# Two-layer graph attention on one core: loads, layer-0 results and first pair's h in another order at both ends

## The chip, the core and the metric

The kernel runs on one core of a Trainium2 chip. A core has five engines with queues of their own: PE (TensorE, matrix multiplication), DVE (VectorE), ACT (ScalarE), POOL (GpSimd) and SP (SyncE, which issues the DMAs here). They are held together by semaphores only. The metric is the device time of one execution in microseconds (us); lower is better.

## What is computed

32 independent graphs of 256 nodes with 256 features go through two layers of masked attention with a residual sum and a layer norm. Cut to what matters:

```python
def layer(x, adj, Wq, Wk, Wv, Wo, bo, gamma, beta):
    sc = einsum('bld,bmd->blm', x @ Wq, x @ Wk) / sqrt(256)
    sc = where(adj == 0, -inf, sc)          # a row without any neighbour: all scores 0
    out = softmax(sc) @ (x @ Wv)
    return layer_norm(x + out @ Wo + bo) * gamma + beta
x = layer(x, adj, *layer0); x = layer(x, adj, *layer1)
```

Both layers use the same `adj`. All of it is float32.

## The kernel before

Work is cut into 64 **items**, one for each (layer, graph). `item_order` sets their order: items 0 to 7 are layer 0 of graphs 0 to 7, items 8 and 9 are layer 1 of graphs 0 and 1, then come groups of four, two of layer 0 and two of layer 1 (items 10 to 57), and items 58 to 63 are layer 1 of graphs 26 to 31. Every engine runs the same loop of 64 **slots**, and in slot k does one step for each of several items. Weights are folded: A = Wq Wkᵀ gives h = A x, and C = Wv Wo. Scores and values of an item come from one row of 12 matmuls, against h and C side by side. To keep float32 accuracy every operand is split in a high and a low half (`xt_hi` by ACT, `xt_lo` by POOL; `hc_hi` by ACT, `hc_lo` by DVE; `v_hi`, `pt_hi` by ACT, `v_lo` by DVE, `pt_lo` by DVE or POOL), and each product is three matmuls.

In slot k, PE transposes the probabilities of item k-2 (`turn`), projects the next h (`project_next`), does scores and values of item k into `ps_sv` and multiplies the probabilities of item k-2 with its values (`average`). The h of items 10 to 61 is projected in pairs, two items in each row of matmuls, one half of the output features in each of two slots; `ps_h` is one bank, so each projection waits until DVE has read the one before it (`hc_lo`). For items of `BY_BLOCKS` (even slots 8 to 56) the probabilities are transposed by DVE in 32x32 blocks (`p_blocks`), through DRAM (`p_bounce`), with POOL making `pt_lo`.

DVE in slot k: `residual` of item k-3 (softmax scale and residual sum), `invert`, `pt_lo`, `blocks_of_mid`, `make_mask` (int32 adjacency to a bfloat16 mask, layer-0 items alone), `low_half_of_h`, `mask_scores` for both halves of the rows with `variance` between them, `centre`, `p_blocks`, `v_lo`. ACT does the softmax exponential (`prob`) after each `mask_scores`, then `v_hi`.

The layer-0 result of item j takes this way: `residual` in slot j+3 (`y_slot`), `normalise` on ACT in slot j+4, `add_beta` on POOL in slot j+4 (`beta_slot`) after `bias_of_x`, `blocks_of_mid` on DVE in slot j+5 (`block_slot`; it transposes into `blocks`), the write `bounce` to DRAM by SP in the same slot, the read back `xt_mid` (four DMAs) in slot `max(block_slot, slot of the layer-1 item - 7)`, then `xt_hi` and `xt_lo` of the layer-1 item. The items 54 and 55 (`BEFORE_LAST_X`) and those after 59 (`prompt`) have a shorter way: `add_beta` is first on POOL, and blocks are made in slot j+4.

`next_x(k)` says which items' x is split in slot k: k+2 up to slot 6, then [9], [10, 11], [12, 13] in slots 7 to 9, then k+4; `x_first` says whether this stands at the start of the slot or after the squares. Before the loop SP issues the loads of weights, x, x transposed (`xt_in`, four buffers) and adjacency of graphs 0 to 3; the x of graph b+4 is loaded within slot b, once `xt_lo` of graph b is done. All DMAs are in SP's one queue of instructions, and a wait in it holds all that stand behind.

Of the kernel before, what the change touches and what calls it, by code (L numbers as in the profile page):

```python
# [62 lines left out]
def gnn_two_layers(nc, x, x_t, adj, weights, out):  # L63
# [67 lines left out]
    def block_slot(j):  # L131

        return beta_slot(j) if prompt(j) else beta_slot(j) + 1
# [51 lines left out]
    with ExitStack() as ctx:  # L185
# [172 lines left out]
        def _(sp):  # L358
# [41 lines left out]
            load_vectors(1)  # L400

            def slot(k):
# [24 lines left out]
                for mid in mid_read(k):  # L427
                    sp.wait_ge(bounced[mid.b4], mid.round * DMA + DMA)
                    if mid.b >= 2:
                        wait_items(sp, xt_lo_done, item(POS[1, mid.b - 2]))  # L430
                    for b in range(QUADS):
                        sp.dma_start(xt_mid[mid.b2][b * QUAD:(b + 1) * QUAD], bounce_out[mid.b4][b]
# [716 lines left out]
```

## Time and profile before

| | us |
|---|---|
| three runs | 409.53, 410.52, 410.76 |
| median | 410.52 |
| the profiled execution | 409.53, of which the span is 407.7 |
| PE busy | 389.1 (95%) |
| DVE busy | 343.9 (84%) |
| POOL busy | 321.3 (79%) |
| ACT busy | 318.2 (78%) |
| granted TensorE clock, mean | 0.992 |

Busy time says how full an engine is over the whole span. What a change in one slot is worth has to be read from the slot, with the start times of its instructions: who was ready, and who came last. Scores of slot k start on PE at 39.16 (k = 4), 45.21, 51.26, 57.31, 64.67, 70.68, 79.50 (k = 10), 85.47, 91.82 and 98.80 (k = 13). From there a group of four slots takes 23.04 us, and slot 31 starts its scores at 203.12 and slot 32 at 208.66; at the end, slots 58 to 63 start theirs at 363.03, 369.38, 374.32, 381.82, 388.77 and 393.39.

### The profile page before, as it was taken

To read this page: it belongs to the slowest core of one execution; us is meant where nothing else is said; L and a number is where in the kernel's file an instruction comes from. 1 tells how busy PE (TensorE), PEld (TensorE's weight loads), DVE (VectorE), ACT (ScalarE), POOL (GpSimd) and SP (SyncE) were. 2 spreads that over 40 slices of the span, in tenths; PEclk is the share of its full clock that TensorE was granted. 3 is DMA by queue.
4 is the path that set the end of the run, shared out by engine and by line. 5 is a ranking of instruction groups with operands and counts; after the bars stand their busy time and mean duration, and the time that the engine had idled before them with its cause. 6 is when DMAs were issued, how large, how long until landed. Compare 5 with 4: busy or idle time off the path is not lost. (4 is left out here: it accounts for less than half of the span.)

```text
span 407.7 us, 8347 instructions
## 1 busy us (share of the span) xinstructions
PE 389.1 (95%) x2206; PEld 339.8 (83%) x2206; DVE 343.9 (84%) x1229; ACT 318.2 (78%) x963; POOL 321.3 (79%) x286
## 2 busy tenths in 40 slices
PE   7989998899999999999999999999999999979992
PEld 7978997687888888888888888888888888868891
DVE  1548999798898979999898988899898998859897
ACT  3457768769988887879888897889888887858783
POOL 0636677788989888998989898998989898666682
PEclk9999999999999999999999999999999999989998
DMA  8983146455555646565656555566555352422122
GB/s 244 330 257 126 41 149 208 153 155 189 187 190 179 207 137 199 168 187 192 186 177 207 187 185 149 176 194 198 179 183 182 105 165 74 136 80 91 51 80 78
DMA packets 78975, 66.88 MB, mean 164 GB/s; under 512 B 6864, under 2 KB 71632, under 8 KB 78928
## 3 DMA queue, kind: packets, MB, share of 16 engines
q1 hardware_dynamic: 78928, 66.35, 51.6%
q8 instruction: 18, 0.29, 0.4%
q14 instruction: 29, 0.24, 0.2%
HBM read 42.99 MB, written 23.33 MB: 163 GB/s over the span
## 5 line engine op out<-in xcount | busy, mean ns | idle before, releaser
L777 ACT ACTIVATE prob<-ps_sv,neg_max 128x256 f32<-128x256 f32 x128 | 60.7, 474 | 53.7 <-DVE neg_max L886 53.6
L585 PE MATMUL ps_sv<-hc_hi,xt_lo 128*128 128x512 f32 x252 | 99.2, 394 | 0.0
L585 PE MATMUL ps_sv<-hc_lo,xt_hi 128*128 128x512 f32 x252 | 98.3, 390 | 0.0
L585 PE MATMUL ps_sv<-hc_hi,xt_hi 128*128 128x512 f32 x252 | 98.2, 390 | 0.0
L886 DVE CUSTOM_DVE_ANT_0 ps_sv<-ps_sv,mask 128x256 f32<-128x256 f32 x128 | 54.4, 426 | 17.2 <-PE ps_sv L585 17.0
L1039 POOL TENSOR_TENSOR xt_lo<-xt_in,xt_hi 128x512 fp32r<-128x512 f32 x31 | 40.4, 1303 | 32.1 <-ACT xt_hi L700 31.9
L738 ACT ACTIVATE normal<-centred,rstd 128x256 f32<-128x256 f32 x124 | 56.4, 509 | 5.6 <-POOL rstd L1083 5.6
L1036 POOL TENSOR_TENSOR xt_lo<-xt_mid,xt_hi 128x512 fp32r<-128x512 f32 x32 | 41.9, 1310 | 20.8 <-ACT xt_hi L696 20.8
L585 PEld LDWEIGHTS ps_sv<-hc_hi,xt_hi 128*128 128x128 f32 x252 | 47.4, 188 | 10.1
L585 PEld LDWEIGHTS ps_sv<-hc_hi,xt_lo 128*128 128x128 f32 x252 | 47.5, 189 | 9.8
L835 DVE TENSOR_TENSOR v_lo<-ps_sv,v_hi 128x512 fp32r<-128x512 f32 x64 | 43.2, 675 | 14.7 <-ACT v_hi L784 14.7
L585 PEld LDWEIGHTS ps_sv<-hc_lo,xt_hi 128*128 128x128 f32 x252 | 47.5, 189 | 9.7
L1083 POOL TENSOR_TENSOR rstd<-var_eps,minus_half 128x2 f32<-128x2 f32 x64 | 45.6, 714 | 6.7 <-DVE var_eps L852 6.7
L784 ACT ACTIVATE v_hi<-ps_sv 128x256 fp32r<-128x256 f32 x128 | 48.5, 379 | 0.0
L527 PE MATMUL ps_h<-xt_hi,a_lo 128*128 128x512 f32 x104 | 43.9, 422 | 4.6 <-POOL xt_lo L1036 2.4
L835 DVE TENSOR_TENSOR hc_lo<-ps_h,hc_hi 128x512 fp32r<-128x512 f32 x62 | 41.9, 675 | 6.7 <-ACT hc_hi L689 5.6
L1077 POOL TENSOR_TENSOR x_bias<-x_in,bo 128x512 f32<-128x512 f32 x32 | 42.0, 1314 | 5.4 <-DVE ps_xt L900 2.7
L1066 POOL TENSOR_TENSOR x_out<-normal,beta 128x512 f32<-128x512 f32 x30 | 38.8, 1296 | 3.5 <-ACT normal L738 3.5
L527 PE MATMUL ps_h<-xt_lo,a_hi 128*128 128x512 f32 x104 | 41.5, 399 | 0.0
L527 PE MATMUL ps_h<-xt_hi,a_hi 128*128 128x512 f32 x104 | 41.3, 397 | 0.0
L475 PE MATMUL ps_o<-v_hi,pt_lo 128*128 128x256 f32 x128 | 36.8, 287 | 2.2 <-DVE pt_lo L835 1.2
L689 ACT ACTIVATE hc_hi<-ps_h 128x512 fp32r<-128x512 f32 x62 | 36.8, 593 | 2.5 <-PE ps_h L475 1.5
(157 smaller groups left out, 1127.4 us busy)
## 6 DMA issues: line engine op xcount, KB each, us to landing
xt_in<-in_x_t_dram SPq DMA_DIRECT2D x32, 256.0 KB, 3.2
adj_in<-in_adj_dram SPq DMA_DIRECT2D x32, 256.0 KB, 4.1
x_in<-in_x_dram SPq DMA_DIRECT2D x32, 256.0 KB, 3.9
bounce<-blocks SPq DMA_DIRECT2D x32, 256.0 KB, 3.1
xt_mid<-bounce SPq DMA_DIRECT2D x128, 64.0 KB, 2.1
out_dram<-x_out SPq DMA_DIRECT2D x30, 256.0 KB, 2.4
p_bounce<-p_blocks SPq DMA_DIRECT2D x25, 256.0 KB, 2.1
w_WvT<-p_bounce SPq DMA_DIRECT2D x52, 64.0 KB, 2.0
```

Of the source, the lines that this page charges most:

```text
L527: last = nc.tensor.matmul(ps_h[:], a[it.layer][:, f, rows], xt[:, first:first + 2, f, :], start=(i == 0), stop=(i == len(terms) - 1))
L585: last = nc.tensor.matmul(ps_sv[it.n2][:, c, :, :], u[:, f, rows], h_and_c(w, k, f), start=(i == 0), stop=(i == len(terms) - 1))
L738: last = nc.scalar.activation(normal[it.n2][:, c, :], centred[it.n2][:, c, :], ACT.Identity, scale=rstd[it.n2][:, c:c + 1])
L777: last = nc.scalar.activation(prob[it.n2][:, c, :], ps_sv[it.n2][:, c, 0, :], ACT.Exp, scale=-1.0, bias=neg_max[it.n2][:, c:c + 1], accum_ ...
L784: last = nc.scalar.activation(v_hi[it.n3][:, c, :], ps_sv[it.n2][:, c, 1, :], ACT.Copy)
L835: nc.vector.tensor_tensor(dst, src, hi.bitcast(F32), ALU.subtract).then_inc(done, 1)
L886: nc.vector.tensor_tensor_reduce(out=ps_sv[it.n2][:, c, 0, :], in0=ps_sv[it.n2][:, c, 0, :], in1=mask[it.mask][:, c, :], scale=1.0, scalar ...
L1036: nc.gpsimd.tensor_tensor(by_block(xt_lo[it.n8]), of_blocks(xt_mid[it.b2]), by_block(xt_hi[it.n8]).bitcast(F32), ALU.subtract).then_inc(xt ...
L1039: nc.gpsimd.tensor_tensor(xt_lo[it.n8][:], xt_in[it.b4][:], xt_hi[it.n8][:].bitcast(F32), ALU.subtract).then_inc(xt_lo_done, 1)
L1066: nc.gpsimd.tensor_tensor(x_out[it.b2][:], normal[it.n2][:], per_row(beta[1]), ALU.add).then_inc(out_done, 1)
L1077: nc.gpsimd.tensor_tensor(x_bias[it.n3][:], src[:], per_row(bo[it.layer]), ALU.add).then_inc(x_bias_done, 1)
L1083: nc.gpsimd.tensor_tensor(rstd[it.n2][:], var_eps[it.n2][:], minus_half[:], ALU.pow).then_inc(rstd_done, 1)
```

## The change

It moves instructions and adds none. In parts:

- **A. Loads at the start.** The x transposed of graphs 4 and 5 is issued among the loads ahead of the loop, behind the adjacency of graph 2 and of graph 3.
- **B. Layer-0 results of items 0 to 7** (`EARLY`): `add_beta` stands before `bias_of_x`, and `blocks_of_mid`, `bounce` and so the read are a slot sooner (slot j+4, the slot of `add_beta`).
- **C. Slots 0 to 9**: h's two halves are made ahead of the rest on ACT and right after `residual` on DVE; the first pair's h (items 10 and 11) is projected in the middle of slot 8 and at the start of slot 9, not at the start and in the middle of slot 9; x of items 9 to 12 is split a slot sooner; `combine_weights(1, 1)` and `split_c(1)` stand after the scores of slot 3.
- **D. All slots**: `make_mask` is before `blocks_of_mid` on DVE (before, it was behind it), and `bounce` is ahead of the loads of x and adjacency in SP's slot.
- **E. Items 50 and 51** (`BEFORE_LAST_PAIR`, graphs 28 and 29): blocks a slot sooner, after `centre`; the reads stand in slots 55 and 56 ahead of `p_bounce`.
- **F. Item 63**: its x is split at the start of slot 61 on ACT and POOL.

The core of the diff (the same edits on SP, ACT and PE for `split_c`, `combine_weights` and the pair are left out):

```diff
+    BEFORE_LAST_PAIR = (POS[0, B - 4], POS[0, B - 3])
+    EARLY = range(8)
...
     def block_slot(j):
 
-        return beta_slot(j) if prompt(j) else beta_slot(j) + 1
+        quick = j in EARLY or j in BEFORE_LAST_PAIR or prompt(j)
+        return beta_slot(j) if quick else beta_slot(j) + 1
+
+    def beta_first(j):
+
+        return j in EARLY or j in BEFORE_LAST_PAIR or prompt(j)
 
     def mid_blocks(k):
 
         return [it for it in at(block_slot, k) if it.layer == 0]
 
+    def read_slot(j):
+
+        if j in BEFORE_LAST_PAIR:
+            return block_slot(j) + 1
+        return max(block_slot(j), POS[1, ORDER[j][1]] - 7)
+
     def mid_read(k):
 
-        return [it for it in at(lambda j: max(block_slot(j), POS[1, ORDER[j][1]] - 7), k) if it.layer == 0]
...
         if k < first:
-            return ([first - 1], [first, first + 1], [first + 2, first + 3])[k - first + 3]
+            return ([first - 1, first], [first + 1, first + 2], [first + 3])[k - first + 3]
         if k + 4 in PAIRED:
             return [k + 4]
         return [k + 2] if PAIRED.stop <= k + 2 < ITEMS else []
 
     def x_first(n, k):
 
-        return ORDER[n][0] == 0 or 14 <= n < 60 or n == PAIRED.stop
+        return n not in (PAIRED.stop - 2, PAIRED.stop - 1)
...
 
-        if k < PAIRED.start or PAIRED.stop <= k + 1 < ITEMS:
+        if k < PAIRED.start - 1 or PAIRED.stop <= k + 1 < ITEMS:
...
+            load_next_xt(item(0))
             load_weight(1, "WvT", vo_loaded)
             load_weight(1, "Wo", vo_loaded)
+            load_adj(3)
             load_x(2)
-            load_adj(3)
+            load_next_xt(item(1))
             load_x(3)
             load_vectors(1)
...
-                if it.layer == 0 and ORDER[k][1] + 4 < B:
-                    wait_items(sp, xt_lo_done, it)
-                    load(xt_in[it.b4], xt_rows[it.b + 4], xt_loaded[it.b4])
+                for mid in mid_blocks(k):
+                    sp.wait_ge(blocks_done, mid.b + 1)
+                    if mid.b >= 4:
+                        wait_items(sp, xt_lo_done, item(POS[1, mid.b - 4]))
+                    sp.dma_start(bounce_in[mid.b4], blocks[mid.b2][:]).then_inc(bounced[mid.b4], DMA)
+                if k > 1 and it.layer == 0 and ORDER[k][1] + 4 < B:
+                    load_next_xt(it)
                 if old is not None and old.layer == 0 and ORDER[k - 2][1] + 4 < B:
...
-                for mid in mid_blocks(k):
-                    sp.wait_ge(blocks_done, mid.b + 1)
-                    if mid.b >= 4:
-                        wait_items(sp, xt_lo_done, item(POS[1, mid.b - 4]))
-                    sp.dma_start(bounce_in[mid.b4], blocks[mid.b2][:]).then_inc(bounced[mid.b4], DMA)
+                for mid in mid_read(k):
+                    if mid.n in BEFORE_LAST_PAIR:
+                        read_mid(mid)
...
+                if k < PAIRED.start and next_h(k) is not None:
+                    high_half_of_h(item(next_h(k)), next_h(k))
...
                 it = item(k)
                 for old in summed(k):
                     residual(old, old.n)
+                if k < PAIRED.start and next_h(k) is not None:
+                    low_half_of_h(item(next_h(k)), next_h(k))
                 if k > 0:
                     invert(item(k - 1))
                 for old in turned(k):
                     if (k == old.n + 2 or old.n == EXTRA) and not by_blocks(old):
                         low_half_of_pt(old)
-                for mid in mid_blocks(k):
-                    blocks_of_mid(mid)
                 if it.layer == 0 and k > 0:
                     make_mask(it)
-                if next_h(k) is not None:
+                for mid in mid_blocks(k):
+                    if mid.n not in BEFORE_LAST_PAIR:
+                        blocks_of_mid(mid)
+                if k >= PAIRED.start and next_h(k) is not None:
                     low_half_of_h(item(next_h(k)), next_h(k))
                 for old in turned(k):
                     if k == old.n + 1 and old.n != EXTRA:
                         low_half_of_pt(old)
                 mask_scores(it, 0)
-                if k == PAIRED.start - 1:
-                    low_half_of_h(item(PAIRED.start + 1), PAIRED.start + 1)
+                if k == PAIRED.start - 2:
...
+                for mid in mid_blocks(k):
+                    if mid.n in BEFORE_LAST_PAIR:
+                        blocks_of_mid(mid)
                 if by_blocks(it):
                     blocks_of_prob(it)
...
                 for old in at(beta_slot, k):
-                    if prompt(old.n):
+                    if beta_first(old.n):
                         add_beta(old)
                 bias_of_x(it, k)
                 for old in at(beta_slot, k):
-                    if not prompt(old.n):
+                    if not beta_first(old.n):
```

`quick` and `beta_first` take the three sets `EARLY`, `BEFORE_LAST_PAIR` and `prompt`.

**DVE, slot 31**, which stands for each of the ten slots 15, 19, ..., 51 that have both a mask and blocks. `w_WqT1` is the buffer of the layer-0 result of item 26, `mask3` the mask of item 31, `hc_lo` the low half of the next pair's h. Before:

```order
L880 RECIPROCAL row_inv0<-row_sum0 128x2
L835 TENSOR_TENSOR pt_lo<-ps_pt,pt_hi 128x512
L958 STREAM_TRANSPOSE blocks0<-w_WqT1 128x4x4x32
L979 TENSOR_SCALAR mask3<-adj_in3 128x512
L835 TENSOR_TENSOR hc_lo<-ps_h,hc_hi 128x512
L886 ISA ps_sv1,neg_max1<-ps_sv1,mask3 128x256
```

With the change:

```order
L909 RECIPROCAL row_inv0<-row_sum0 128x2
L864 TENSOR_TENSOR pt_lo<-ps_pt,pt_hi 128x512
L1014 TENSOR_SCALAR mask3<-adj_in3 128x512
L993 STREAM_TRANSPOSE blocks0<-w_WqT1 128x4x4x32
L864 TENSOR_TENSOR hc_lo<-ps_h,hc_hi 128x512
L915 ISA ps_sv1,neg_max1<-ps_sv1,mask3 128x256
```

The mask and the transposition of the blocks have changed places; `hc_lo` and the score masks stand behind both as they did.

**POOL, slots 9 and 10.** `w_WkT1` and `w_WqT0` are the sums with beta of items 5 and 6, `x_bias` the sums with bo. Before:

```order
L1077 TENSOR_TENSOR x_bias0<-w_WkT0,bo1 128x512
L1061 TENSOR_TENSOR w_WkT1<-normal1,beta0 128x512
L1036 TENSOR_TENSOR xt_lo<-xt_mid0,xt_hi 128x2x2x128
L1036 TENSOR_TENSOR xt_lo<-xt_mid1,xt_hi 128x2x2x128
L1083 TENSOR_TENSOR rstd0<-var_eps0,minus_half 128x2
L1039 TENSOR_TENSOR xt_lo<-xt_in2,xt_hi 128x512
L1045 TENSOR_TENSOR pt_lo<-w_WvT1,pt_hi 128x2x2x128
L1077 TENSOR_TENSOR x_bias1<-x_in0,bo0 128x512
L1061 TENSOR_TENSOR w_WqT0<-normal0,beta0 128x512
```

With the change:

```order
L1071 TENSOR_TENSOR xt_lo<-xt_mid1,xt_hi 128x2x2x128
L1096 TENSOR_TENSOR w_WkT1<-normal1,beta0 128x512
L1112 TENSOR_TENSOR x_bias0<-w_WkT0,bo1 128x512
L1118 TENSOR_TENSOR rstd0<-var_eps0,minus_half 128x2
L1074 TENSOR_TENSOR xt_lo<-xt_in2,xt_hi 128x512
L1080 TENSOR_TENSOR pt_lo<-w_WvT1,pt_hi 128x2x2x128
L1096 TENSOR_TENSOR w_WqT0<-normal0,beta0 128x512
L1112 TENSOR_TENSOR x_bias1<-x_in0,bo0 128x512
```

One `xt_lo` of slot 9 is gone to slot 8, and the sum with beta stands ahead of the bias sum; in slot 10 two operations, `xt_lo` and `pt_lo`, are still ahead of it.

**SP, slots 54 to 56.** `bounce0` and `bounce1` are the writes of graphs 28 and 29, `xt_mid0` and `xt_mid1` their reads. Before:

```order
L422 DMA p_bounce1<-p_blocks 128x512
L438 DMA w_Wo1<-p_bounce1 32x4x128 x4
L416 DMA bounce0<-blocks0 128x512
L432 DMA xt_mid0<-bounce0 32x4x128 x4
L416 DMA bounce1<-blocks1 128x512
L422 DMA p_bounce0<-p_blocks 128x512
L426 DMA out_dram<-x_out0 128x2x256
```

With the change:

```order
L437 DMA bounce0<-blocks0 128x512
L453 DMA p_bounce1<-p_blocks 128x512
L465 DMA w_Wo1<-p_bounce1 32x4x128 x4
L437 DMA bounce1<-blocks1 128x512
L428 DMA xt_mid0<-bounce0 32x4x128 x4
L428 DMA xt_mid1<-bounce1 32x4x128 x4
L453 DMA p_bounce0<-p_blocks 128x512
```

The write of graph 28 has moved ahead of slot 54's `p_bounce1`; its read now stands behind the write of graph 29, and the read of graph 29 ahead of slot 56's `p_bounce0`.

## Rows read from the trace of the kernel before

**Rows 1.** The page's first part: busy us, share, instructions of each engine.

```profile
PE 389.1 (95%) x2206; PEld 339.8 (83%) x2206; DVE 343.9 (84%) x1229; ACT 318.2 (78%) x963; POOL 321.3 (79%) x286
```

**Rows 2.** Who waited for whom, PE: us in total, times, longest us.

```profile
PE ps_h L527 <- POOL xt_lo L1036: 2.4, 1, 2.4
PE ps_h L527 <- DVE hc_lo L835: 2.2, 2, 1.6
PE ps_h L475 <- POOL xt_lo L1036: 1.7, 2, 1.1
PE ps_o L475 <- DVE pt_lo L835: 1.2, 1, 1.2
```

**Rows 3.** Windows: stretch, us, busy of PE PEld DVE ACT POOL, PEclk, DMA, GB/s.

```profile
45.21:51.26 6.05, 6.05 (x42) 5.56 (x41) 5.67 (x21) 4.51 (x15) 3.71 (x4) 1.00 0.23 76
...
360.00:370.00 10.00, 9.69 (x43) 8.25 (x44) 6.38 (x25) 6.58 (x21) 6.23 (x7) 0.83 0.16 53
```

**Rows 4.** Timeline of slots 31 and 32: start, us, engine, line, out<-in, [idle before].

```profile
203.65 1.30 POOL L1077 TENSOR_TENSOR x_bias<-x_in,bo 128x512 f32<-128x512 f32 x1
204.17 0.70 DVE L958 STREAM_TRANSPOSE blocks<-w_WqT 128x512 f32<-128x512 f32 x1
204.79 0.44 DVE L979 TENSOR_SCALAR mask<-adj_in 128x512 bf16<-128x512 int32 x1
205.15 0.68 DVE L835 TENSOR_TENSOR hc_lo<-ps_h,hc_hi 128x512 fp32r<-128x512 f32 x1
...
209.74 1.30 POOL L1045 TENSOR_TENSOR pt_lo<-w_Wo,pt_hi 128x512 fp32r<-128x512 f32 x1
211.38 0.28 PE L475 MATMUL ps_o<-v_hi,pt_lo 128*128 128x256 f32 x1
```

**Rows 5.** Timeline: a mask behind a POOL operation in slot 11, and slots 23 and 24.

```profile
88.03 1.30 POOL L1061 TENSOR_TENSOR w_WkT<-normal,beta 128x512 f32<-128x512 f32 x1
88.09 1.52 DVE L979 TENSOR_SCALAR mask<-adj_in 128x512 bf16<-128x512 int32 x1
...
157.75 1.30 POOL L1077 TENSOR_TENSOR x_bias<-x_in,bo 128x512 f32<-128x512 f32 x1
158.59 0.75 DVE L979 TENSOR_SCALAR mask<-adj_in 128x512 bf16<-128x512 int32 x1
...
163.85 1.30 POOL L1045 TENSOR_TENSOR pt_lo<-w_Wo,pt_hi 128x512 fp32r<-128x512 f32 x1
165.20 0.39 PE L475 MATMUL ps_o<-v_hi,pt_lo 128*128 128x256 f32 x1
```

**Rows 6.** Timeline of the front: slots 2, 9, 10 and 11.

```profile
25.55 0.63 ACT L700 ACTIVATE xt_hi<-xt_in 128x512 fp32r<-128x512 f32 x1 [2.50 <-DMA xt_in<-in_x_t_dram]
...
76.57 0.69 DVE L835 TENSOR_TENSOR hc_lo<-ps_h,hc_hi 128x512 fp32r<-128x512 f32 x1 [2.48 <-ACT hc_hi L689]
...
80.47 0.69 DVE L958 STREAM_TRANSPOSE blocks<-w_WkT 128x512 f32<-128x512 f32 x1
80.56 1.29 POOL L1045 TENSOR_TENSOR pt_lo<-w_WvT,pt_hi 128x512 fp32r<-128x512 f32 x1
...
84.00 0.48 PE L527 MATMUL ps_h<-xt_hi,a_lo 128*128 128x512 f32 x1
```

**Rows 7.** Timeline of the end: slots 55 to 60 and 62.

```profile
347.81 1.73 SPq L432 DMA_DIRECT2D xt_mid<-bounce  x4
...
354.71 1.93 SPq L432 DMA_DIRECT2D xt_mid<-bounce  x4
...
355.36 1.30 POOL L1077 TENSOR_TENSOR x_bias<-w_WkT,bo 128x512 f32<-128x512 f32 x1 [1.12 <-DVE ps_o L900]
...
359.00 1.26 POOL L1036 TENSOR_TENSOR xt_lo<-xt_mid,xt_hi 128x512 fp32r<-128x512 f32 x1 [1.09 <-ACT xt_hi L696]
360.31 0.80 PE L527 MATMUL ps_h<-xt_hi,a_lo 128*128 128x512 f32 x1 [2.44 <-POOL xt_lo L1036]
...
373.96 0.60 PE L459 MATMUL ps_h<-ident,prob 128*128 128x128 f32 x4
...
386.88 0.39 PE L475 MATMUL ps_h<-xt_hi,a_lo 128*128 128x256 f32 x1 [0.64 <-POOL xt_lo L1036]
```

More of the change, by code:

```diff
@@ L131, in block_slot @@
     def block_slot(j):
[L133 removed]
+        quick = j in EARLY or j in BEFORE_LAST_PAIR or prompt(j)
+        return beta_slot(j) if quick else beta_slot(j) + 1
+    def beta_first(j):
+        return j in EARLY or j in BEFORE_LAST_PAIR or prompt(j)
     def mid_blocks(k):
         return [it for it in at(block_slot, k) if it.layer == 0]
+    def read_slot(j):
+        if j in BEFORE_LAST_PAIR:
+            return block_slot(j) + 1
+        return max(block_slot(j), POS[1, ORDER[j][1]] - 7)
     def mid_read(k):
[L141 removed]
+        return [it for it in at(read_slot, k) if it.layer == 0]
     def by_blocks(it):
@@ L394, in _, with read_mid @@
             load_adj(2)
+            load_next_xt(item(0))
             load_weight(1, "WvT", vo_loaded)
             load_weight(1, "Wo", vo_loaded)
+            load_adj(3)
             load_x(2)
-            load_adj(3)
+            load_next_xt(item(1))
             load_x(3)
             load_vectors(1)
+            def read_mid(mid):
+                sp.wait_ge(bounced[mid.b4], mid.round * DMA + DMA)
+                if mid.b >= 2:
+                    wait_items(sp, xt_lo_done, item(POS[1, mid.b - 2]))
+                for b in range(QUADS):
+                    sp.dma_start(xt_mid[mid.b2][b * QUAD:(b + 1) * QUAD], bounce_out[mid.b4][b]
+                                 ).then_inc(turned_loaded[mid.b2], DMA)
             def slot(k):
                 it, old = item(k), item(k - 2)
-                if it.layer == 0 and ORDER[k][1] + 4 < B:
-                    wait_items(sp, xt_lo_done, it)
-                    load(xt_in[it.b4], xt_rows[it.b + 4], xt_loaded[it.b4])
+                for mid in mid_blocks(k):
[5 more added lines that the diff above has]
+                    load_next_xt(it)
                 if old is not None and old.layer == 0 and ORDER[k - 2][1] + 4 < B:
@@ L427, in slot @@
                 for mid in mid_read(k):
[L428 to L432, printed above, removed]
-                                     ).then_inc(turned_loaded[mid.b2], DMA)
+                    if mid.n not in BEFORE_LAST_PAIR:
+                        read_mid(mid)
                 if by_blocks(it):
@@ L587, in scores_and_values @@
                     last.then_inc(sv_psum[c], 1)
-                    if k == PAIRED.start - 1 and c == 0:
-                        project_pair(item(PAIRED.start + 1), 1)
+                    if k == PAIRED.start - 2 and c == 0:
+                        project_pair(item(PAIRED.start), 0)
             def turn(it):
@@ L643, in slot @@
                         turn(old)
-                if k == 3:
-                    combine_weights(1, 1)
                 if k > 0:
@@ L649, in slot @@
                     first_values()
+                if k == 3:
+                    combine_weights(1, 1)
                 for old in turned(k):
@@ L784, in slot @@
                     last = nc.scalar.activation(v_hi[it.n3][:, c, :], ps_sv[it.n2][:, c, 1, :], ACT.Copy)
-                    if k == PAIRED.start - 1 and c == 0:
-                        high_half_of_h(item(PAIRED.start + 1), PAIRED.start + 1)
+                    if k == PAIRED.start - 2 and c == 0:
+                        high_half_of_h(item(PAIRED.start), PAIRED.start)
                 last.then_inc(v_hi_done, 1)
+                if k == 3:
+                    split_c(1)
                 if k == LAST:
@@ L928, in slot @@
                         low_half_of_pt(old)
-                for mid in mid_blocks(k):
-                    blocks_of_mid(mid)
                 if it.layer == 0 and k > 0:
                     make_mask(it)
-                if next_h(k) is not None:
+                for mid in mid_blocks(k):
+                    if mid.n not in BEFORE_LAST_PAIR:
+                        blocks_of_mid(mid)
+                if k >= PAIRED.start and next_h(k) is not None:
                     low_half_of_h(item(next_h(k)), next_h(k))
@@ L938, in slot @@
                 mask_scores(it, 0)
-                if k == PAIRED.start - 1:
-                    low_half_of_h(item(PAIRED.start + 1), PAIRED.start + 1)
+                if k == PAIRED.start - 2:
+                    low_half_of_h(item(PAIRED.start), PAIRED.start)
                 for old in summed(k):
```

9 lines of the change are left out of this document (5 added, 4 removed).

## The prediction, made before the changed kernel was run

> **What bounds the kernel now.** I read the busy shares first [rows 1]: PE is busy for 95% of the span, but DVE, ACT and POOL are no cheap followers at 78 to 84%. Then the waits of PE [rows 2]: only some 9 us in all, few and long, so outside of them PE sets the pace. By the timeline their places are these: 1.2 at 27.45 (slot 2, `pt_lo` late), 1.1 in slot 8 (`xt_lo` of item 9 late, 63.14), 1.6 in the middle of slot 9 and 0.6 in slot 12 (both for `hc_lo`), 2.4 before slot 58 (360.31) and 0.6 before slot 62 (386.88) [rows 2, 6, 7]. The change goes for these places. Third, the windows [rows 3]: in slot 5 DVE is busy for 5.67 of 6.05 us, so at the front DVE is nearly as full as PE. And around 360 the granted clock is 0.83 of full speed: TensorE ran there on its lower level of 1.2 GHz, right after the wait of 2.44 us, for about 3.4 us ((1 - 0.83) x 10 x 2), in which it did the work of 1.7.
>
> Last I looked at how much room the regular slots have, since edit D touches all of them. In slot 32 PE starts the average of item 30 at 211.38, and POOL has its `pt_lo` done at 209.74 + 1.30 = 211.04 [rows 4]. That is 0.34 us of room in each group of four slots, 0.29 if 0.05 is counted for the semaphore.
>
> **Edit D, the mask ahead of the blocks.** Rows of the mask come in two lengths. In slot 31 it takes 0.44 us, in slot 11 it takes 1.52 [rows 4, 5]. The slow one starts at 88.09, just after a POOL operation that began at 88.03 and ends at 89.33; the mask ends at 89.61. In slot 31 POOL's `x_bias` ends at 203.65 + 1.30 = 204.95, the mask at 205.23. In slot 23 they are 159.05 and 159.34 [rows 5]. So a mask that is issued while POOL works ends 0.28 us after that operation, whenever it was issued. The block transposition does not care: 0.70 us beside `x_bias` [rows 4]. Before, the transposition ran from 204.17 while `x_bias` held the mask off, so the wait was used. With the change the mask is issued at 204.17, still ends at 205.23, and only then comes the transposition, 0.62 us from start to start (204.79 - 204.17). `hc_lo` starts 0.62 later, and everything behind it: score masks, exponential, `v_hi`, the next `xt_hi` on ACT, then `xt_lo` and `pt_lo` on POOL. POOL idles ahead of that `xt_lo` for ACT, so nothing there takes the delay up.
>
> The Trainium skill, in "SBUF — State Buffer", section "SBUF: two separate sides", says that VectorE and GpSimd share one pair of ports under an exclusive lock, held for a whole instruction, and that the later one fully blocks. By that rule the mask can't be let in during `x_bias`, and the term below stands; were the port only shared in bandwidth, a mask of 0.41 us would end at 204.58, `hc_lo` would start at its old time and the term would be 0. The trace agrees with the lock: 1.52 against 0.44 us.
>
> What 0.62 costs PE: 0.62 - 0.29 = 0.33, and 0.1 for the weight loads that no longer run ahead, 0.43. The trace has a smaller case of its own: in slot 23 the mask took 0.75, so 0.31 more than in slot 31; in slot 24 `pt_lo` ended at 163.85 + 1.30 = 165.15 and PE started at 165.20, later than at its own pace, and slot 24 was 0.23 longer than its like (6.21 against 5.98 from one start of scores to the next). The group starts anew from PE each time (DVE waits for PE's scores two slots on), so the loss repeats: ten slots, 15 to 51, at 0.43 make **+4.3**. Bounds: 10 x 0.62 = +6.2 if no room is left, and 0 if POOL's and DVE's places shift against each other so that the mask falls between two operations. I take the middle one, since eight of the other nine groups stand as slot 31 does, mask 0.41 to 0.45, `x_bias` 0.5 ahead (slot 23 is the other).
>
> **Edits A to C, the front.** A loads x of graph 4 sooner: it landed at 25.55, 2.50 us after ACT was free for it [rows 6], behind five more loads; issued 6 us sooner it is there in time. That takes the 1.2 of slot 2 away; moving `combine_weights` takes 0.4 more. B and C take the 1.1 of slot 8 and the 1.6 of slot 9. If the other engines followed, the front would give -1.2 - 0.4 - 1.1 - 1.6 - 0.6 = -4.9. They don't, by my working. DVE is 94% full in slots like 5 [rows 3], and B gives it one transposition more before slot 8 (0.62), C puts the wait for h right behind `residual` (in slot 4 some 1.3 us until PE has projected), and B makes DVE wait in the same slot for POOL's sum with beta (0.9 in slot 4, and where two `xt_lo` stand ahead of it in slot 8, 1.3). With A and the moved weights DVE comes to slot 4 about 3.1 us sooner (1.2 and 0.4 of PE's waits, and the 1.5 of `combine_weights` behind its score masks); 0.6 + 1.3 + 0.9 eat 2.8, and it leaves the slot 0.3 sooner. The h of the first pair is projected in the middle of slot 8, and needs `hc_lo` of item 9, behind DVE's `residual`: the wait of 1.6 moves there from slot 9, and DVE's own wait of 2.48 for the pair's second half [rows 6] is traded for 1.5 for its first half and the 1.3 above. So slots 8 and 9 are even. Slot 10 is worse: before, DVE transposed at 80.47 a sum made a slot ago; now it is that of the same slot, which POOL makes after `pt_lo` (80.56 + 1.29) [rows 6], so until 83.15. DVE has nothing to do from 80.8 to 83.15, and `hc_lo` ends at 84.4 in place of 82.7. PE wanted it at 84.00 [rows 6]: 0.4 late, and 0.1 for the refill. From there one slot without a transposition (12) gives DVE its place back. The front: **+0.5**. Bounds: -4.9 if no wait takes the place of those removed, +2.2 if the wait in slot 8 grows past 2 us and the clock falls as at 360 (1.7).
>
> **Edit E, the last pair of layer 0.** The wait of 2.44 at 360.31 is for `xt_lo` of item 61, 359.00 + 1.26 [rows 7], whose x was read by SP only at 354.71, behind the `p_bounce` of slot 56. Now its read is issued right behind that of graph 28, at about 349.5, and lands some 5 us sooner. But graph 28's own read gains nothing: it was issued at 347.81, and now stands behind the write of graph 29, whose blocks DVE has at about 347.3. So ACT's wait for it in slot 56 stays, and with it DVE's and POOL's times: `x_bias` at 355.3, `x_out`, and then `xt_lo` from 357.8 to 359.05. **PE starts 1.25 sooner**, after a wait of 1.2 in place of 2.44; waits of 1.6 in this trace were followed by no lower clock, so I take that the 1.7 at the low clock go too. PE is then 2.9 ahead, but only 1.5 remains: in slot 58 DVE waits for POOL's sum of graph 30, and the chain rstd, `pt_lo`, sum, blocks, `hc_lo`, score masks of slots 58 and 59 moves by 1.25 alone, so that the transposition of item 59 (373.96 [rows 7]) can't go before 372.4. Term **-1.5**; if the clock falls all the same, -1.25; if graph 28's read lands later, beside the write of graph 29, -0.8.
>
> **Edit F.** The wait before 386.88 goes (0.6 of idle, 0.8 from pace), and POOL's rstd need no longer stand behind that `xt_lo`. At the end DVE is again nearly full, and I let PE keep 0.5: **-0.5** (0 to -0.8).
>
> **Sum.** 4.3 + 0.5 - 1.5 - 0.5 = +2.8. The profiled execution took 409.53, so with the change 412.3. It is the fastest of three, 1.0 under their median of 410.52; against the median the sum gives **413.3 us**.
>
> **Rivals.** (a) *The middle is free*: POOL's and DVE's places shift, or the delay of 0.62 ends in idle time. Against it are ten like masks and the case of slot 24. Then 0.5 - 2.0 = -1.5: 409.0. (b) *The front pays*: DVE keeps the lead that A gives, because the waits for the sums are shorter than I put them; it decides at slot 10, whether `hc_lo` is there when PE wants it. DVE's fill of 94% speaks against it. Some 4 us of the 4.9 then remain: 4.3 - 4.0 - 2.0 = -1.7: 408.8. (c) *The last pair comes no sooner*: the write of graph 29 and the read of graph 28 share the DMA engines and SP's queue, the wait before slot 58 stays with its low clock, and the wait in slot 8 costs the clock too: 4.3 + 2.2 - 0.5 = +6.0: 416.5; without the clock in slot 8, 414.8.
>
> **How the numbers follow.** Forecast 0.55, (a) 0.18, (b) 0.12, (c) 0.15. Three runs of this kernel can't tell less than about 0.3%, 1.2 us, from no change; so below 409.3 is faster and above 411.7 slower. Of the forecast 0.47 lies above 411.7 and 0.08 within; of (a) half is faster and half within; of (b) 0.11 is faster; (c) is slower. Together faster 0.20, same 0.18, slower 0.62. The range takes in the middle of (a) and the milder half of (c): 409.0 to 415.5. The forecast's own range is 411.3 to 415.3.
>
> **What would show it.** Right: in slots 15, 19, ..., 51 the mask is 1.0 us long and starts half a microsecond into `x_bias`, a group of four slots takes 23.4 to 23.5 us and not 23.04, and PE waits for POOL's `pt_lo` in slots 16, 20, ..., 52. DVE waits for POOL's sums in slots 4, 8 and 10. PE's wait before slot 58 is 1.0 to 1.4, at full clock after it. Wrong: groups of 23.04 (then (a)); scores of slot 13 starting under 97.5 (then (b)); the wait before slot 58 still over 2 us (then (c)).

## The result, and the profile of the changed kernel

The changed kernel took 415.48 us (median of four, 414.81 to 415.73), the kernel before 410.02 beside it (408.86 to 410.76). The ratio is 1.0133, 95% interval 1.0104 to 1.0162: 5.5 us slower. The forecast was 413.3. The time lies in the stated range, 409.0 to 415.5, by 0.02 us, and 0.2 above what was given to the forecast's own case: the direction was forecast, but the size was about half of what came, and that the range still holds it is luck. The profiled execution took 415.53 us, 6.0 over that of before, where the forecast had 2.8.

The first row of the page, which answers to [rows 1]: busy us, share, instructions.

```profile
PE 391.7 (95%) x2206; PEld 337.2 (81%) x2206; DVE 348.3 (84%) x1229; ACT 316.6 (77%) x963; POOL 321.4 (78%) x286
```

The instructions are the same in number. DVE is busy 4.4 us longer with them, 348.3 against 343.9. Who waited for whom, on PE, answers to [rows 2]: us in total, times, longest.

```profile
PE ps_o L502 <- POOL pt_lo L1080: 4.1, 12, 0.8
PE ps_h L554 <- DVE hc_lo L864: 2.8, 4, 1.8
PE ps_xt L502 <- DVE pt_lo L864: 2.6, 5, 1.0
PE ps_h L554 <- POOL xt_lo L1071: 1.3, 1, 1.3
```

The waits before were few and long. Now the 2.4 for `xt_lo` is 1.3, but 12 waits for POOL's `pt_lo` stand at the top (4.1 us; two waits of 0.9 in all before), and five for DVE's (2.6 us).

To see where the time went I cut the span at the starts of the scores (the first 128x512 matmul of L612 in each slot), us from one to the next:

| from slot to slot | before | changed | difference |
|---|---|---|---|
| start to 1 | 18.54 | 18.27 | -0.3 |
| 1 to 3 | 14.36 | 10.87 | -3.5 |
| 3 to 8 | 31.77 | 33.77 | +2.0 |
| 8 to 10 | 14.83 | 16.10 | +1.3 |
| 10 to 13 | 19.30 | 21.17 | +1.9 |
| 13 to 55 | 243.20 | 248.28 | +5.1 |
| 57 to 61 | 28.30 | 27.17 | -1.1 |
| 61 to 63 | 11.57 | 12.24 | +0.7 |

So the front costs 1.4, the middle 5.1, and the end gives 0.5; the stretch 55 to 57 is the same in both. Two rows need a word. Of the -3.5 and of the +2.0, 1.6 is the eight matmuls of `combine_weights`, which stood ahead of the scores of slot 3 and now stand behind them: from slot 1 to 8 the change gains 1.5. And the -0.3 of the first row says nothing of the change, since slot 1 starts anywhere from 17.75 to 18.74 in the traces of this document.

Three stretches of the timeline show how. First the middle, slots 27 and 31, which answer to [rows 4]; the columns are start, duration, engine, line, operation.

```profile
183.59 1.30 POOL L1112 TENSOR_TENSOR x_bias<-x_in,bo 128x512 f32<-128x512 f32 x1
184.11 1.07 DVE L1014 TENSOR_SCALAR mask<-adj_in 128x512 bf16<-128x512 int32 x1
185.10 0.70 DVE L993 STREAM_TRANSPOSE blocks<-w_WvT 128x512 f32<-128x512 f32 x1
190.28 1.30 POOL L1080 TENSOR_TENSOR pt_lo<-w_Wo,pt_hi 128x512 fp32r<-128x512 f32 x1
191.64 0.39 PE L502 MATMUL ps_o<-v_hi,pt_lo 128*128 128x256 f32 x1 [0.15 <-POOL pt_lo L1080]
...
207.58 1.31 POOL L1112 TENSOR_TENSOR x_bias<-x_in,bo 128x512 f32<-128x512 f32 x1
207.78 1.40 DVE L1014 TENSOR_SCALAR mask<-adj_in 128x512 bf16<-128x512 int32 x1
209.10 0.70 DVE L993 STREAM_TRANSPOSE blocks<-w_WqT 128x512 f32<-128x512 f32 x1
214.28 1.28 POOL L1080 TENSOR_TENSOR pt_lo<-w_Wo,pt_hi 128x512 fp32r<-128x512 f32 x1
215.62 0.39 PE L502 MATMUL ps_o<-v_hi,pt_lo 128*128 128x256 f32 x1 [0.57 <-POOL pt_lo L1080]
```

The mask is issued half a microsecond into POOL's sum with bo and ends 0.29 behind it (185.18 against 184.89); only then come the blocks. Seven of the ten masks take 1.07 or 1.08. Three take 1.29 to 1.40 (slots 23, 31, 35), where DVE reached the mask only 0.2 to 0.3 into the sum. In the slot behind a mask of the first kind, PE waits for POOL's `pt_lo` and the slot lasts 0.41 longer than before (slots 16, 20, 28, 40, 44 and 48), behind the second kind 0.6 to 0.8 (24, 32, 36). Slot 52, behind the last mask, is no longer than before: there PE had waited 0.15 for `pt_lo` already, and the slot took 6.39 in both kernels.

Second the front, slots 3 to 10, for edits A to C.

```profile
37.75 0.69 DVE L864 TENSOR_TENSOR hc_lo<-ps_h,hc_hi 128x512 fp32r<-128x512 f32 x1 [1.19 <-ACT hc_hi L716]
40.61 0.71 DVE L993 STREAM_TRANSPOSE blocks<-w_WqT 128x512 f32<-128x512 f32 x1 [1.18 <-POOL w_WqT L1096]
43.95 0.48 DVE L929 SCALAR_TENSOR_TENSOR ps_o<-ps_o,row_inv,x_bias 128x256 f32<-128x256 f32 x1
46.46 0.39 PE L502 MATMUL ps_xt<-v_hi,pt_lo 128*128 128x256 f32 x1 [0.58 <-DVE pt_lo L864]
60.97 0.71 DVE L993 STREAM_TRANSPOSE blocks<-w_Wo 128x512 f32<-128x512 f32 x1 [1.18 <-POOL w_Wo L1096]
66.24 0.47 PE L554 MATMUL ps_h<-xt_hi,a_lo 128*128 128x512 f32 x1 [1.78 <-DVE hc_lo L864]
68.06 0.71 DVE L993 STREAM_TRANSPOSE blocks<-w_WqT 128x512 f32<-128x512 f32 x1 [1.30 <-POOL w_WqT L1096]
82.41 0.39 PE L502 MATMUL ps_o<-v_hi,pt_lo 128*128 128x256 f32 x1 [0.52 <-POOL pt_lo L1080]
83.64 0.71 DVE L993 STREAM_TRANSPOSE blocks<-w_WqT 128x512 f32<-128x512 f32 x1 [2.41 <-POOL w_WqT L1096]
```

DVE waits for the h right behind `residual` in slot 4 (1.19), and for a sum of the same slot in slots 4, 7, 8 and 10. Its `residual` at 43.95 stood at 44.29 before:

```profile
44.29 0.48 DVE L900 SCALAR_TENSOR_TENSOR ps_o<-ps_o,row_inv,x_bias 128x256 f32<-128x256 f32 x1
```

The wait of PE for the first pair's h is still there, 1.78 us in the middle of slot 8, and in slot 10 PE waits for POOL's `pt_lo` too.

Third the end: slots 58, 59, 61 and 62, which answer to [rows 7].

```profile
365.75 0.50 PE L554 MATMUL ps_h<-xt_hi,a_lo 128*128 128x512 f32 x1 [1.32 <-POOL xt_lo L1071]
379.23 0.66 PE L486 MATMUL ps_h<-ident,prob 128*128 128x128 f32 x4 [0.80 <-ACT prob L804]
390.55 3.74 DVE L892 SCALAR_TENSOR_TENSOR centred<-y,neg_mean,gamma 128x256 f32<-128x256 f32 x4
391.02 1.56 POOL L1112 TENSOR_TENSOR x_bias<-w_WqT,bo 128x512 f32<-128x512 f32 x1
392.54 1.46 POOL L1101 TENSOR_TENSOR x_out<-normal,beta 128x512 f32<-128x512 f32 x1
397.25 0.39 PE L502 MATMUL ps_xt<-v_hi,pt_lo 128*128 128x256 f32 x1 [1.04 <-DVE pt_lo L864]
```

The wait of [rows 7] before slot 58 is 1.32 in place of 2.44. But the four centrings of slot 61 now take 3.74 us. The same row before:

```profile
385.20 2.69 DVE L863 SCALAR_TENSOR_TENSOR centred<-y,neg_mean,gamma 128x256 f32<-128x256 f32 x4
```

Two POOL sums run beside them, and in slot 62 PE waits 1.04 for what DVE does next.

### The profile page after: what moved, and what is told of

It reads as the page before. It is cut to its first block and busy times, and to the rows that moved or that the text cites. A ratio compares the mean times of both kernels' runs of the same rounds, so it can differ in the third digit from the quotient of the medians.

```text
span 413.7 us, 8347 instructions
## 1 busy us (share of the span) xinstructions
PE 391.7 (95%) x2206; PEld 337.2 (81%) x2206; DVE 348.3 (84%) x1229; ACT 316.6 (77%) x963; POOL 321.4 (78%) x286
## 5 line engine op out<-in xcount | busy, mean ns | idle before, releaser
L612 PE MATMUL ps_sv<-hc_hi,xt_lo 128*128 128x512 f32 x252 | 98.7, 392 | 0.0
L612 PE MATMUL ps_sv<-hc_lo,xt_hi 128*128 128x512 f32 x252 | 98.1, 389 | 0.0
L612 PE MATMUL ps_sv<-hc_hi,xt_hi 128*128 128x512 f32 x252 | 98.1, 389 | 0.0
L612 PEld LDWEIGHTS ps_sv<-hc_hi,xt_hi 128*128 128x128 f32 x252 | 47.3, 188 | 10.0
L612 PEld LDWEIGHTS ps_sv<-hc_hi,xt_lo 128*128 128x128 f32 x252 | 47.4, 188 | 9.7
L612 PEld LDWEIGHTS ps_sv<-hc_lo,xt_hi 128*128 128x128 f32 x252 | 47.4, 188 | 9.6
L502 PE MATMUL ps_o<-v_hi,pt_lo 128*128 128x256 f32 x128 | 37.8, 295 | 4.6 <-POOL pt_lo L1080 4.1
```

Source lines behind the costliest of these rows:

```text
L612: last = nc.tensor.matmul(ps_sv[it.n2][:, c, :, :], u[:, f, rows], h_and_c(w, k, f), start=(i == 0), stop=(i == len(terms) - 1))
```

## The experiments

My theory: D costs because a mask can't run beside a POOL sum; B costs at the front because DVE waits there for sums of the same slot; F costs because the centring is held as the mask is. The rivals: another cause in the new order on SP, a mask that is slow in its place for another reason, a front in which DVE's fill alone eats the lead. The experiments were measured in three groups, each with the kernel before beside it; its median was 408.9 to 409.1, and ratios are against it.

**e1: the blocks ahead of the mask again, from slot 12 on, in the changed kernel.**

```diff
-                if it.layer == 0 and k > 0:
-                    make_mask(it)
-                for mid in mid_blocks(k):
-                    if mid.n not in BEFORE_LAST_PAIR:
-                        blocks_of_mid(mid)
+                if k >= 12:
+                    for mid in mid_blocks(k):
+                        if mid.n not in BEFORE_LAST_PAIR:
+                            blocks_of_mid(mid)
+                if it.layer == 0 and k > 0:
+                    make_mask(it)
+                for mid in mid_blocks(k):
+                    if k < 12 and mid.n not in BEFORE_LAST_PAIR:
+                        blocks_of_mid(mid)
```

> The changed kernel, with the block transposition back ahead of the mask on DVE from slot 12 on; all else as changed. Theory (the mask is held off by the POOL operation in progress, and the transposition no longer fills that wait): from the scores of slot 15 to those of slot 55 230.4 to 231.7 us as before, not 236.8, and the time 5.1 us under the changed kernel: about 410.4, within 0.3% of the kernel before. Rival (SP's new order, or the shift of the ends, slows the middle): 236 and 415 us stay.

Measured: 410.53 us, ratio 1.0046 (1.0031 to 1.0062), 4.95 under the changed kernel. Slots 13 to 55 take 243.30 in place of 248.28; front and end stay as in the changed kernel. Against the kernel before it is 0.46% slower, where I had expected less than 0.3%: what is left are the front and the end.

**e2: the same order alone, in the kernel before, slots 12 to 51.**

```diff
-                for mid in mid_blocks(k):
-                    blocks_of_mid(mid)
+                if k < 12 or k > 51:
+                    for mid in mid_blocks(k):
+                        blocks_of_mid(mid)
                 if it.layer == 0 and k > 0:
                     make_mask(it)
+                if 12 <= k <= 51:
+                    for mid in mid_blocks(k):
+                        blocks_of_mid(mid)
```

> The kernel before, with one edit: in slots 15, 19, ..., 51 the mask stands ahead of the block transposition on DVE. Theory: the mask is 1.0 to 1.1 us long in these ten slots, groups of four slots take 23.45 us and more in place of 23.04, 4.2 to 5.1 us in all: about 415. Rival: no change, 410.

Measured: 411.81, ratio 1.0072 (1.0044 to 1.0100), +2.9 against the median of before. That is under what was expected (about 415); slots 13 to 55, however, take 247.33 in its profile, 4.1 over before. In the two profiles the rest is outside the stretch: slot 1 starts 0.8 sooner (17.75 against 18.54), and the end is 0.3 shorter. So in the traces D costs 4.1 us in the kernel before and 5.0 in the changed one, all of it in the middle; by the medians it is 2.9 and 4.95. The difference lies in slots 32, 36 and 54: the first two lose 0.41 each in place of 0.8 and 0.6, and slot 54 nothing in place of 0.26. Why was not tested.

**e3: SP's new order alone**, the write of the blocks ahead of the slot's loads (the same lines are taken out behind them).

```diff
+                for mid in mid_blocks(k):
+                    sp.wait_ge(blocks_done, mid.b + 1)
...
                 if it.layer == 0 and ORDER[k][1] + 4 < B:
                     wait_items(sp, xt_lo_done, it)
```

> The kernel before, with one edit: in SP's slot the write of the blocks to DRAM stands ahead of the loads of x and adjacency. Theory: those loads have slots of room, no change, 409.5 to 411. Rival (this order holds up a load that something waits for): 1 us and more slower, with waits of ACT for DMA in the middle.

Measured: 409.24, ratio 1.0006 (0.9986 to 1.0027). No difference that can be seen.

**e4 and e5: what holds the mask.** In the changed kernel POOL's sum with bo (e4), and in e5 the sum with beta behind it too (an edit of the same form in `add_beta`), cover 2 of 512 columns in slots 15, 19, ..., 51; the rest of these sums is left out. Each was executed once.

```diff
+                if k in range(15, 52, 4):
+                    nc.gpsimd.tensor_tensor(x_bias[it.n3][:, 0, 0:2], src[:, 0, 0:2], bo[it.layer][:, 0:2],
+                                            ALU.add).then_inc(x_bias_done, 1)
+                    return
```

> The changed kernel, with POOL's sum with bo in slots 15, 19, ..., 51 done for 2 of 512 columns, so that POOL is not at work when the mask is issued there; the rest of these ten sums is left out. Theory of the lock: the mask takes 0.41 to 0.45 us although it stands ahead of the transposition, DVE's low half of h starts as soon as in the kernel before, and groups take 23.04: about 5 us under the changed kernel, 410 to 411. Rival (the mask itself is slower in this place, whatever POOL does): masks of 1.07 and 415 stay. If POOL's next sum, moved forward, falls on the mask instead, the mask is 1.0 or more and the run tells less.

> The changed kernel, but in slots 15, 19, ..., 51 POOL's sum with bo and the sum with beta behind it are made for 2 of 512 columns; the rest of both is left out. e4_short_bias shortened the sum with bo alone, and the mask then lay on the sum with beta (207.21 + 1.28 = 208.49, the mask ended at 208.78) and stayed at 1.20 us. Theory (a mask is held until the POOL operation beside it has ended, whichever it is): with both gone it takes 0.41 to 0.45 us in all ten slots, groups of four slots take 23.04 to 23.1, and the time is 410 to 411. Rival (the mask is slow in this place for another reason, such as loads that are written meanwhile): masks of 1.0 or more, groups of 23.4, 415.3.

e4 took 415.27 us, as if nothing had changed. Its timeline in slot 31:

```profile
207.06 0.19 POOL L1113 TENSOR_TENSOR x_bias<-x_in,bo 128x2 f32<-128x2 f32 x1
207.21 1.28 POOL L1096 TENSOR_TENSOR w_WkT<-normal,beta 128x512 f32<-128x512 f32 x1
207.58 1.20 DVE L1014 TENSOR_SCALAR mask<-adj_in 128x512 bf16<-128x512 int32 x1
```

The next sum has moved up under the mask, and holds it to 208.78, 0.29 behind its own end. With both short (e5), the same place:

```profile
205.96 0.21 POOL L1117 TENSOR_TENSOR x_bias<-x_in,bo 128x2 f32<-128x2 f32 x1
206.11 0.21 POOL L1097 TENSOR_TENSOR w_WkT<-normal,beta 128x2 f32<-128x2 f32 x1
206.48 0.42 DVE L1014 TENSOR_SCALAR mask<-adj_in 128x512 bf16<-128x512 int32 x1
```

All ten masks take 0.41 to 0.43, and slots 13 to 55 take 243.32, as with the blocks first. So it is the POOL operation beside the mask that costs the 5 us, whichever it is. The execution took 411.65, 0.65 over the upper end of what I expected; in it the clock fell in slot 8, and slots 1 to 13 took 1.1 more than in the changed kernel (below).

**e6: edit A in the kernel before**, with SP's order of e3, and with one part of C: `combine_weights` and `split_c` stay behind the scores of slot 3. **e7: the same and E.** Both are the changed kernel with the other edits taken back. The lines that set them (`BEFORE_LAST_PAIR` is emptied in e6 alone):

```diff
-    EARLY = range(8)
+    EARLY = range(0)
-    BEFORE_LAST_PAIR = (POS[0, B - 4], POS[0, B - 3])
+    BEFORE_LAST_PAIR = ()
-            return ([first - 1, first], [first + 1, first + 2], [first + 3])[k - first + 3]
+            return ([first - 1], [first, first + 1], [first + 2, first + 3])[k - first + 3]
-        return n not in (PAIRED.stop - 2, PAIRED.stop - 1)
+        return ORDER[n][0] == 0 or 14 <= n < 60 or n == PAIRED.stop
```

> The kernel before with edit A alone (x of graphs 4 and 5 loaded sooner, the combined weights and their split behind the scores of slot 3), and the order of SP that e3_sp_order_only showed to be neutral. Theory 1 (DVE is nearly full in the front and eats the lead, whatever B and C do): slot 13 starts 80.0 to 80.5 us after slot 1, as before, and the time is within 0.5 us of before. Theory 2 (A gives, and B and C take it back): slot 13 starts some 2 to 3 us sooner after slot 1 than before, and the time is 2 to 3 us under that of before, 406 to 407.

> As e6, and edit E (blocks and read of graphs 28 and 29 sooner). Theory 1: E alone gives 1.1 to 1.5, so 1.1 to 1.5 us under e6. Theory 2 (POOL and DVE give it back in slots 59 to 62 when F is not there): as e6 within 0.3. Of slots 57 to 59 both expect 13.4 in place of 15.9 us.

e6 took 407.12, ratio 0.9973 (0.9953 to 0.9994); slot 13 starts 77.83 after slot 1, 80.26 before. e7 took 406.07, ratio 0.9945 (0.9924 to 0.9967): **faster than both kernels**. Edit A with the moved `combine_weights` gives 2.4 us in the traces (1.8 by the medians) as long as B and the rest of C aren't there: theory 2 holds. e6 doesn't part A from that move. In e1 slot 13 starts 81.90 after slot 1, so B, the rest of C and the mask ahead of the blocks in slots up to 11 cost 4.1 together. Edit E gives 1.05 more (slots 55 to 63 take 50.27 against 51.31).

**e8: e1 without F.**

```diff
-        return n not in (PAIRED.stop - 2, PAIRED.stop - 1)
+        return n not in (PAIRED.stop - 2, PAIRED.stop - 1, PAIRED.stop + 1)
```

> e1_blocks_first (the changed kernel with the blocks ahead of the mask) without edit F, so the low half of x of item 63 is made by POOL late in slot 61, as before. Theory (with F gone the sum with bo no longer falls on DVE's centring, whose two inputs are both in SBUF, and the four rows of the centring in slot 61 take 2.7 in place of 3.7 us): slot 62 starts 0.9 later after slot 61, but slot 63 1.5 sooner after slot 62, and the time is 0.6 to 0.7 us under e1: 409.8. Rival (F pays 0.5, as forecast): 0.5 us over e1: 411.0.

Measured: 410.18, ratio 1.0044 (1.0022 to 1.0066); by the medians 0.35 under e1, where 0.6 to 0.7 was expected and which the medians can't tell from nothing. In the traces slots 61 to 63 take 11.58 in place of 12.24, and the four centrings 2.69. Its profile is 1.05 longer at the front. The windows of slot 8 show why; stretch, us, busy of PE PEld DVE ACT POOL, PEclk, DMA, GB/s, first of e1, then of e8.

```profile
66.00:68.00 2.00, 1.39 (x6) 1.21 (x7) 1.12 (x3) 1.75 (x7) 2.00 (x2) 1.00 0.74 191
68.00:70.00 2.00, 2.00 (x12) 1.70 (x12) 1.09 (x3) 0.46 (x2) 1.64 (x2) 1.00 0.00 0
```

```profile
66.00:68.00 2.00, 1.50 (x6) 1.27 (x7) 1.02 (x3) 1.64 (x6) 2.00 (x2) 0.96 0.73 185
68.00:70.00 2.00, 2.00 (x6) 1.56 (x5) 1.09 (x3) 0.58 (x3) 1.51 (x2) 0.50 0.06 22
```

After a wait of 1.78 us in e1 the granted clock stayed at 1.00; after one of 1.80 in e8, at the same place, it was 0.50.

**e12: what holds the centring**, e1 with POOL's two sums beside it covering 2 of 512 columns and the rest of both left out; one execution.

```diff
+                if k == 62:
+                    nc.gpsimd.tensor_tensor(x_bias[it.n3][:, 0, 0:2], src[:, 0, 0:2], bo[it.layer][:, 0:2],
+                                            ALU.add).then_inc(x_bias_done, 1)
+                    return
...
+                    if it.n == 58:
+                        nc.gpsimd.tensor_tensor(x_out[it.b2][:, 0, 0:2], normal[it.n2][:, 0, 0:2], beta[1][:, 0:2],
+                                                ALU.add).then_inc(out_done, 1)
+                        return
```

> e1_blocks_first, but POOL's sum with bo of item 62 and its sum with beta of item 58, which run beside DVE's centring in slot 61, are made for 2 of 512 columns; the rest of both is left out. Theory (a centring with both inputs in SBUF is held by a POOL operation, as the mask is): its four rows, 3.74 us in e1 and 2.69 without F, take 1.8 (two rows of 0.87 where it stands alone), PE's wait of 1.04 for pt_lo in slot 62 is gone, slots 61 to 63 take at most 11.2 in place of 12.24, and the time is about 1 us under e1. Rival (the centring is slow there by itself, by its inputs or by ACT's reading of y): 2.7 us or more, and 12.2.

```profile
385.81 1.67 DVE L892 SCALAR_TENSOR_TENSOR centred<-y,neg_mean,gamma 128x256 f32<-128x256 f32 x4
386.29 0.45 POOL L1121 TENSOR_TENSOR x_bias<-w_WqT,bo 128x2 f32<-128x2 f32 x1
387.76 0.20 POOL L1106 TENSOR_TENSOR x_out<-normal,beta 128x2 f32<-128x2 f32 x1 [1.02 <-ACT normal L765]
```

The four centrings take 1.67 in place of 3.74 and slots 61 to 63 take 10.68 in place of 12.24; PE's wait of 1.04 is gone. The execution took 409.27, 1.66 under the profiled one of e1 although its front is 1.1 longer. So the centring is held by POOL's sums as the mask is. With F the sums lie on it for 3.0 us; without F, `xt_lo` of item 63 lies there for 1.5, and they come later.

**e9 to e11: the front taken apart.** e9 is e7 with the mask ahead of the blocks in slots 5 to 11; e10 is e9 with B (`EARLY = range(8)`); e11 is e9 with C and without B.

> e7_x_sooner_last_pair (the kernel before with A and E) with the mask ahead of the blocks in slots 5 to 11 alone. In e7 the masks of slots 6, 7 and 11 take 1.52 us: the blocks (0.62 from start to start) carry them just past the end of POOL's sum with bo and into its sum with beta (50.39 against 50.34). Theory (the side of a POOL boundary on which the mask is issued decides): mask first there ends at the sum with bo, so hc_lo comes 0.6 sooner in slots 6, 7 and 11 and 0.6 later in slot 5; the wait of 2.2 in the middle of slot 9 shrinks by about 0.6, slot 13 starts 77.2 after slot 1 in place of 77.8, and the time is 0.6 to 1.2 us under e7. Rival (edit D costs at the front as it does in the middle): slot 13 at 78.4, 0.6 over e7.

> e9_mask_first_front and edit B (blocks of items 0 to 7 a slot sooner, behind the sum with beta of the same slot). Edits B and C together cost about 4.1 us between slots 1 and 13 (81.9 in e1, 77.8 in e7). Theory (it is B: DVE waits for POOL's sums in slots 4, 8, 10): slot 13 starts 2 to 4 us later than in e9. Rival (it is C): within 0.5 us of e9.

> e9_mask_first_front and edit C (x of items 9 to 13 and the first pair's h a slot sooner, h ahead of the row sums in DVE's and ACT's slots), without B. Theory (it is B that costs): within 0.5 us of e9. Rival (it is C: DVE waits for h right behind residual, and the wait of 1.8 goes to slot 8): slot 13 starts 2 to 4 us later than in e9.

e9: 405.98, ratio 0.9917 (0.9891 to 0.9943), but spread from 403.98 to 407.14. Against e7 (406.07) no difference can be told, and neither side of my expectation can be seen in the median: the mask ahead of the blocks costs nothing in the front that the medians show. Its profile, the slowest of its executions, shows both at work: PE's wait in slot 9 fell from 2.19 to 0.95, but the blocks of slot 6 left 1.4 later (51.91 against 50.50), and ACT waited for them:

```profile
60.02 0.63 ACT L723 ACTIVATE xt_hi<-xt_mid 128x512 fp32r<-128x512 f32 x1 [2.66 <-DMA xt_mid<-bounce]
```

For the `xt_lo` behind it PE then waited 1.98 in slot 7, and ran at the lower clock after it (granted 0.50 from 63.04 to 65.04). This is the profile of one execution; what makes two of the others 3 us faster was not settled.

e10: 409.06, ratio 0.9999 (0.9983 to 1.0016), **3.1 over e9**, measured in one group. DVE waits 1.18, 1.94 and 2.43 for POOL's sums in slots 4, 8 and 10, and PE waits 3.02 for `hc_lo` in slot 9, with the lower clock after it. In the traces slot 13 comes 2.5 later after slot 1 than in e9 (81.68 against 79.16). So B alone takes back what A gives. e8 is e10 with C, measured in another group: 1.0044 against 0.9999, so C adds up to 1.8 (1.3 to slot 13 in the traces, both with the clock down once).

e11 took 421.23, ratio 1.0291 (1.0265 to 1.0317), outside both expectations: without B the x that C wants a slot sooner isn't there.

```profile
63.97 0.63 ACT L723 ACTIVATE xt_hi<-xt_mid 128x512 fp32r<-128x512 f32 x1 [5.26 <-DMA xt_mid<-bounce]
```

So e11 says nothing of C's own price. It shows that B is what C needs, and B is the dearer one.

## Why the prediction was right in sign, and where its sizes were off

**Edit D, +4.3 forecast, +5.0 measured** (5.1 in the traces, 4.95 by e1). The mechanism is the one forecast, step by step: mask into the sum with bo, held to 0.29 behind its end, blocks and `hc_lo` late, POOL's `pt_lo` late in the next slot, PE waits. e5 shows that it is all of it. The regular group lost 0.41, forecast 0.43: in slot 28 PE starts the average 3.04 us after the scores, where it was 2.72, so 0.32 of the 0.33 forecast, and the rest is the 0.1 for the weight loads. The step that was mis-sized is "ten like masks", in both directions. Three groups had masks of 1.29 to 1.40 and lost 0.6 to 0.8 in the slot behind. Slots 22 and 30 lost 0.2 and 0.1 just ahead of two of them. I read it as small shifts that count in full once the room of 0.3 is gone; no run tests that. The last group did not stand as slot 31 did: slot 52 had no room before, and lost nothing; slot 54 lost 0.26. Rival (a), a middle that is free, is refuted by nine groups of ten.

**Edits A to C, +0.5 forecast, +1.4 measured.** That A's lead would be lost held, with its causes: DVE's waits for sums in slots 4, 8 and 10 were put at 0.9, 1.3 and 2.3, and were 1.18, 1.30 and 2.41; its wait for h in slot 4 was put at 1.3 and was 1.19. "It leaves the slot 0.3 sooner" held as well: the `residual` behind slot 4 starts at 43.95, and at 44.29 before.

Two steps missed. "Slots 8 and 9 are even": they took 1.3 more. The wait for the first pair's h did move to slot 8 (1.78 in place of 1.63), but PE also waits 0.26 and 0.36 there, where it had not waited. And slot 10, put at 0.4 and 0.1 and nothing behind it: slots 10 to 12 took 1.9 more. The wait of 0.53 for `hc_lo` is the one forecast (0.4), but 0.52 for POOL's `pt_lo` and 0.40 for DVE's in slot 11 stand beside it, and 0.22 and 0.77 follow, where 0.57 and 0.73 stood before. Against these 3.2 the slots 1 to 8 gave 1.5, which the forecast had put at nothing, and the start 0.3, so that a part of the miss is hidden. What the forecast left out ahead of slot 8 is a wait of DVE in slot 7 (1.18); that the later waits come from it is likely but not tested by itself. Rival (b), a front that pays some 4 us, was wrong for the change as a whole; A with the moved `combine_weights` does pay by itself, 2.4 us by e6.

**Edit E, -1.5 forecast, -1.1 measured.** The wait went from 2.44 to 1.32, forecast 1.2, at full clock as forecast. The step that missed is the worth of the clock. I took some 0.25 of the 1.7 at the low clock as gained beyond the 1.25. e6 has a wait of 2.47 there after which the granted clock stayed at 1.00, and its slots 57 to 61 take 28.19, against 28.30 before, where it fell [rows 3]. e3 and e2 agree: waits of 2.27 and 2.28, the first with the clock down behind it and the second with the clock up, and 28.10 and 27.99 for these slots. So the low clock had cost 0.1: where PE is ahead, as in e6 and in the changed kernel, it waits 0.8 in slot 59 for ACT's `prob`. The gain is that of the wait, 2.44 - 1.32, and no more. Rival (c), a last pair that comes no sooner, did not come about.

**Edit F, -0.5 forecast, +0.7 measured.** The wait before slot 62 went, as forecast (0.9 from slot 61 to 62), but 1.55 came back in the next slot. That POOL's rstd need no longer stand behind that `xt_lo` held. The step that failed is the 0.5 that PE was to keep: two sums stood behind that `xt_lo` too, and they moved forward onto the centring. The page of the Trainium skill that the forecast names, "SBUF — State Buffer", section "SBUF: two separate sides", counts VectorE operations with two SBUF inputs among those that the lock can hold, against a GpSimd operation that reads SBUF. This centring reads `y` and `gamma` from SBUF, and both sums read SBUF. e12 agrees: 1.67 us against 3.74. I applied the rule to the mask alone.

The signed errors by the table: D +0.8, front +0.9, E +0.4, F +1.2. Before rounding they make the 3.2 between 2.8 and 6.0. All went one way. In D, the front and F it was a full follower (DVE, and POOL behind it) that lost room which I had counted as there; in E it was the clock. Rival (c) named 414.8 without the clock in slot 8, nearer to 415.5 than my 413.3, by a cause that did not come about.

## What to carry to other kernels

Before an operation is moved on DVE or POOL, list what runs beside it on the other one, before and after: an operation that can be held belongs behind one that can't, so that the hold runs out under it, and work moved away from POOL pulls the next POOL sum forward onto something else. An earlier issue on the producer's side is worth nothing if the consumer must then wait for a sum of its own slot; undo each part of a bundle by itself, since here loads moved (2.4 us, with `combine_weights`) and one pair read sooner (1.05 us) were faster, and lay hidden under others that cost 5.0 (D), 4.1 (B and the rest of C) and 0.7 (F), all by the traces.
